# Single mean products, key sums on GpSimd and a new order at the end of a fused attention kernel

## The diff under test

- The mean of the weights becomes one product: VectorE first adds the two halves of the weights (`add_halves`). The bias row is spread among the first filler matmuls. The load of `tokw` moves from ScalarE's queue to the head of SyncE's.
- ScalarE places the text rows before the exponential of tile 3; VectorE makes the logits of chunk 3 before its statistics.
- The text keys are summed on GpSimd. The sums of tiles 4 and 5 come after the first query product; the second query product, its exponential and its epsilon come after those of tile 7.
- At the end, the low-rank product is made tile by tile and copied by ScalarE; the roots are spread from their column, broadcast as the weights of a product with the identity; `b2` is added by GpSimd; up products use seven banks, and all stand before the down products; VectorE writes all three results.

```diff
-SCORES = [..., ("k", 8), ("q", 0), ("q", 1), ("k", 6), ("k", 7)]
+SCORES = [..., ("k", 8), ("q", 0), ("k", 6), ("k", 7), ("q", 1)]
-POOLED = 6
+POOLED = [0, 1, 2, 3, 4, 5, 8]
-        R_BANK, X2_BANK, P_BANK, ROOT_BANK, U_BANK, F_BANK = [0, 3, 1], [2, 6, 7], 4, 5, 2, [6, 7, 4, 5]
+        R_BANK, X2_BANK, P_BANK, ROOT_BANK = [0, 3, 1], [2, 6, 7], 4, 5
+        F_BANK, U_BANK, Y2_BANK = [0, 3, 1, 2, 6, 7, 4], 5, [3, 1, 2]
 # SyncE; the same load is taken from ScalarE's queue
+            sp.dma_start(tokw[:], tok_w).then_inc(tok_in, 16)
             load_cols(0)
 # GpSimd
+            sum_k(8)
...
+            for t in range(TILES2):
+                r = ROWS2[t]
+                pool.wait_ge(y_copied, t + 1)
+                nc.gpsimd.tensor_tensor(yb[0:r, t, :], y2[0:r, t, :], b2r[0:r, :], ALU.add).then_inc(yb_ready, 1)
 # ScalarE
+            place_txt()
             exp_k(3)
-            place_txt()
...
             exp_k(8)
+            exp_q(0)
             evacuate(3)
-            exp_q(0)
-            exp_q(1)
             exp_k(6)
             exp_k(7)
+            exp_q(1)
...
+            act.wait_ge(p_done, 1)
+            nc.scalar.activation(p_raw[:], ps[:, P_BANK, 0:N2], ACT.Copy).then_inc(p_copied, 1)
...
-            act.wait_ge(y_done, 2)
-            nc.scalar.activation(res[:, 1, :], ps[:, R_BANK[1], 0:D], ACT.Copy).then_inc(fin_ready[1], 1)
 # VectorE
+            def add_halves(dst, raw, loaded, added):
+                dve.wait_ge(loaded, 16)
+                nc.vector.tensor_tensor(dst[:], raw[:, 0, :], raw[:, 1, :], ALU.add).then_inc(added, 1)
...
-            query_eps(1)
...
             ins.then_inc(kvm_ready, 1)
+            query_eps(1)
...
-            dve.wait_ge(p_done, 1)
+            dve.wait_ge(p_copied, 1)
             dve.wait_ge(root_done, 1)
-            nc.vector.tensor_copy(roots[:], ps[:, ROOT_BANK, 0:N2]).then_inc(roots_ready, 1)
-            dve.wait_ge(roots_ready, 1)
-            nc.vector.tensor_tensor(pr[:], ps[:, P_BANK, 0:N2], roots[:], ALU.mult).then_inc(pr_ready, 1)
+            nc.vector.tensor_tensor(pr[:], ps[:, ROOT_BANK, 0:N2], p_raw[:], ALU.mult).then_inc(pr_ready, 1)
 # TensorE
-            keep_busy(14 * P)
+            keep_busy(12 * P)
+            spread_bias()
+            keep_busy(2 * P)
             hidden(0)
-            keep_busy(P)
-            pe.wait_ge(kv_in, 16)
+            keep_busy(2 * P)
+            energies(0)
             pe.wait_ge(warm_set, 1)
-            mean_of(wkv_raw, ps[:, MEAN_BANK, 0:2 * D], 0)
-            energies(0)
-            mean_of(wkv_raw, ps[:, MEAN_BANK, 0:2 * D], 1)
-            spread_bias()
+            mean_of(wkv_sum, wkv_added, ps[:, MEAN_BANK, 0:2 * D]).then_inc(mean_done, 1)
...
-            sums(4)
             project(6)
             turn_queries()
-            sums(5)
             score(8)
             project(7)
             turn(6)
+            qproj(0)
             turn(7)
-            qproj(0)
-            key_sums(kphi[:, slot(TXT_TILE)], TXT, True, False)
+            sums(4)
+            sums(5)
             sums(8)
-            pe.wait_ge(ksum_ready, POOLED)
-            key_sums(ksum, P, False, False)
-            qproj(1)
-            keep_busy(2 * P, 1)
             score(6)
-            keep_busy(2 * P, 1)
+            pe.wait_ge(ksum_ready, len(POOLED))
+            key_sums(ksum, P, True, False)
             score(7)
             sums(6)
             key_sums(kphi[:, slot(6)], P, False, False)
+            qproj(1)
             sums(7)
             key_sums(kphi[:, slot(7)], P, False, True)
...
+            def low_rank(t):
+                pe.wait_ge(y2T_ready, t + 1)
+                for k in range(KD):
+                    ins = nc.tensor.matmul(ps[:, P_BANK, own_cols(t)], u1c[:, k, :], y2T[:, k, own_cols(t)], start=k == 0, stop=k == KD - 1)
+                if t == TILES2 - 1:
+                    ins.then_inc(p_done, 1)
...
+                ins = nc.tensor.matmul(ps[:, ROOT_BANK, own_cols(t)], rs2[0:r, t:t + 1].to_broadcast([r, P]), idn[0:r, 0:r], start=True, stop=True)
...
+            keep_busy(P, IDLE2_BANK)
+            turn_y(0)
+            turn_y(1)
+            keep_busy(P, IDLE2_BANK)
+            low_rank(0)
+            turn_y(2)
+            low_rank(1)
+            low_rank(2)
+            keep_busy(3 * P, IDLE2_BANK)
             for t in range(TILES2):
                 spread_root(t)
-            add_bias(1)
-            add_bias(2)
+            keep_busy(2 * P, IDLE3_BANK)
...
-            up_pair(0)
-            up_pair(2)
-            up_pair(4)
-            down_pair(0)
-            up_pair(6)
-            down_pair(2)
-            down_pair(4)
-            down_pair(6)
+            for i in range(FT):
+                if i >= len(F_BANK):
+                    pe.wait_ge(gelu_ready, i - len(F_BANK) + 1)
+                up(i)
+            for i in range(FT):
+                pe.wait_ge(gelu_ready, i + 1)
+                down(i)
```

More of the change, by code:

```diff
@@ L77 @@
 SCALE_OF = {e: i for i, e in enumerate(SCALES)}
-SCORES = [("k", 0), ("k", 1), ("k", 2), ("k", 3), ("k", 4), ("k", 5), ("k", 8), ("q", 0), ("q", 1), ("k", 6), ("k", 7)]
+SCORES = [("k", 0), ("k", 1), ("k", 2), ("k", 3), ("k", 4), ("k", 5), ("k", 8), ("q", 0), ("k", 6), ("k", 7), ("q", 1)]
 TURN_OF = {e: i for i, e in enumerate(SCORES)}
@@ L140, in build @@
         wq = sb("wq", [P, KD, D])
+        wkv_sum = sb("wkv_sum", [P, 2 * D])
+        wq_sum = sb("wq_sum", [P, D])
+        u1_sum = sb("u1_sum", [P, P])
         orf = sb("orf", [P, P])
@@ L194, in build @@
         ve2 = sb("ve2", [P, TILES2])
+        yb = sb("yb", [P, TILES2, D])
+        p_raw = sb("p_raw", [P, N2])
         rs2 = sb("rs2", [P, TILES2])
-        rdiag = sb("rdiag", [P, TILES2, P])
         y2 = sb("y2", [P, TILES2, D])
@@ L199, in build @@
         pr = sb("pr", [P, N2])
-        roots = sb("roots", [P, N2])
         act_ff = sb("act_ff", [P, FT, N2])
@@ L217, in build @@
         KVT_BANK, DEN_BANK, NUM_BANK = [1, 2], [6, 7], [4, 5]
-        R_BANK, X2_BANK, P_BANK, ROOT_BANK, U_BANK, F_BANK = [0, 3, 1], [2, 6, 7], 4, 5, 2, [6, 7, 4, 5]
-        IDLE2_BANK = 5
+        R_BANK, X2_BANK, P_BANK, ROOT_BANK = [0, 3, 1], [2, 6, 7], 4, 5
+        F_BANK, U_BANK, Y2_BANK = [0, 3, 1, 2, 6, 7, 4], 5, [3, 1, 2]
+        IDLE2_BANK, IDLE3_BANK = 5, 2
         ids_in, idn_in, tok_in, row_in, kv_in, txtb_in, orf_in, out_in, qry_in, rest_in = (sem(n) for n in (
@@ L228, in build @@
         orf_ready = sem("orf_ready")
-        roots_ready = sem("roots_ready")
+        wkv_added, wq_added, u1_added = sem("wkv_added"), sem("wq_added"), sem("u1_added")
+        yb_ready, p_copied = sem("yb_ready"), sem("p_copied")
         u1_mean_done, u1_centred = sem("u1_mean_done"), sem("u1_centred")
@@ L244, in build @@
         wo_done, y_copied, y_turned, y2T_ready = (sem(n) for n in ("wo_done", "y_copied", "y_turned", "y2T_ready"))
-        rdiag_ready, root_done, p_done, pr_ready, ff_done, gelu_ready = (sem(n) for n in (
-            "rdiag_ready", "root_done", "p_done", "pr_ready", "ff_done", "gelu_ready"))
+        root_done, p_done, pr_ready, ff_done, gelu_ready = (sem(n) for n in (
+            "root_done", "p_done", "pr_ready", "ff_done", "gelu_ready"))
         u_done, u_ready, y_done = sem("u_done"), sem("u_ready"), sem("y_done")
@@ L351, in sum_k @@
                 pool.wait_ge(phi_ready, TURN_OF["k", g] + 1)
[L352 to L355, removed]
+                r, before = ROWS[g], POOLED.index(g)
+                a = kphi[:, 0, :, :, 0:P] if before == 1 else ksum[0:r]
+                if before >= 2:
+                    pool.wait_ge(ksum_ready, before)
+                nc.gpsimd.tensor_tensor(ksum[0:r], a, kphi[0:r, slot(g), :, :, 0:P], ALU.add).then_inc(ksum_ready, 2 if before == 1 else 1)
             def residual_rows():
@@ L382, in _ @@
                 nc.gpsimd.tensor_tensor(rs2[0:r, t:t + 1], ve2[0:r, t:t + 1], mhalf[0:r, 0:1], ALU.pow).then_inc(rstd2_ready, 1)
+            pool.wait_ge(rest_in, 16)
+            for t in range(TILES2):
+                r = ROWS2[t]
+                pool.wait_ge(y_copied, t + 1)
+                nc.gpsimd.tensor_tensor(yb[0:r, t, :], y2[0:r, t, :], b2r[0:r, :], ALU.add).then_inc(yb_ready, 1)
         @block.scalar
@@ L386, in _ @@
             act.dma_start(ids[:], ids_in_dram).then_inc(ids_in, 16)
-            act.dma_start(tokw[:], tok_w).then_inc(tok_in, 16)
             act.dma_start(brow[:], kv_b).then_inc(row_in, 16)
@@ L507, in _ @@
                 act.wait_ge(ff_done, i + 1)
-                nc.scalar.activation(act_ff[:, i, :], ps[:, F_BANK[i % 4], 0:N2], ACT.Gelu_apprx_tanh,
+                nc.scalar.activation(act_ff[:, i, :], ps[:, F_BANK[i % len(F_BANK)], 0:N2], ACT.Gelu_apprx_tanh,
                                      bias=b1f[:, FORDER[i]:FORDER[i] + 1]).then_inc(gelu_ready, 1)
-            act.wait_ge(y_done, 2)
-            nc.scalar.activation(res[:, 1, :], ps[:, R_BANK[1], 0:D], ACT.Copy).then_inc(fin_ready[1], 1)
```

(71 more changed lines are left out.)

## The computation

```python
h = _L0_tok_ref(x, tok_W1, tok_b1, tok_W2, tok_b2)      # x * softmax over an axis of length 1, of tanh(x @ W1 + b1) @ W2 + b2
h = concatenate([h, one_hot(x_txt) @ txt_w], axis=1)    # 2 x (1024 + 32) x 256
# attention of x = layernorm(h), 16 heads of 16, m = 64 features
q, k, v = split(x @ Wq.T + bq), split(x @ Wk.T + bk), split(x @ Wv.T + bv)
phi(x) = (exp(x @ orf.T / d_k**0.25 - sum(x*x) / (2 * sqrt(d_k))) + 1e-6) / sqrt(m)
kv, ksum = einsum("bhlm,bhld->bhmd", phi(k), v), sum(phi(k), axis=2)
h = h + ((phi(q) @ kv) / (phi(q) . ksum)) @ Wo.T + bo
# feed-forward of x = layernorm(h)
h = h + gelu((x @ U1) @ V1 + b1) @ U2 @ V2 + b2
```

## Baseline

| what | value |
|---|---|
| time, median of 3 runs | 92.89 us (90.34 to 94.16) |
| profiled execution's own time | 90.84 us |
| its span on the slowest core (core 2); all cores | 89.0 us; 85.3 to 89.0 us |
| mean granted TensorE clock, cores 0 to 7 | 0.981, 1.0, 0.962, 1.0, 1.0, 0.998, 1.0, 1.0 |
| busy: TensorE, VectorE, ScalarE, GpSimd | 79.6, 34.8, 30.7, 23.0 us |
| chain that ended last | PE 77%, DMA 7%, ACT 5%, DVE 4%, issue 3% |

### One profiled run, no edit

One profiled execution on the slowest core, in us unless ns is written; L12 is line 12 of the kernel. 1 busy time (PEld: TensorE's weight loads), 2 busy tenths in 40 slices (PEclk: granted clock), 3 DMA queues, 4 the chain that ended last, 5 costly groups with the idle time before them and its releaser, 6 DMA issues.

```text
span 89.0 us, 1868 instructions; the slowest of 8 cores (85.3 to 89.0 us)
## 1 busy us (share of the span) xinstructions
PE 79.6 (89%) x774; PEld 49.5 (56%) x774; DVE 34.8 (39%) x117; ACT 30.7 (35%) x57; POOL 23.0 (26%) x30
## 2 busy tenths in 40 slices
PE   5997999999999979789999979779599979979980
PEld 5995436545884836747756446566246447333430
DVE  0030289858237867556203023300467083300041
ACT  0600222032674403140464444444138160173210
POOL 2051003011003219999999400000000043000000
PEclk9999999999999999999999999999999999955589
DMA  0899997899600000000000000000000000000003
GB/s 17 147 279 305 160 119 103 235 401 316 264 21 4 7 0 0 0 0 7 0 0 0 0 7 0 0 4 7 0 0 7 0 0 0 0 0 0 0 0 122
DMA packets 2810, 5.64 MB, mean 63 GB/s; under 512 B 457, under 2 KB 1233, under 8 KB 2674
## 3 DMA queue, kind: packets, MB, share of 16 engines
q1 hardware_dynamic: 2320, 5.19, 21.8%
q0 software_dynamic: 48, 0.13, 1.8%
q10 hardware_dynamic: 434, 0.20, 1.1%
HBM read 5.25 MB, written 0.27 MB: 62 GB/s over the span
## 4 chain that ended last, share of the span: by engine, by line
PE 77%; DMA 7%; ACT 5%; DVE 4%; issue 3%; ACTq 0%; DVEq 0%
PE ps L809 17%; DMA tokw<-in_tok_w 7%; PE ps L904 7%; PE ps L909 5%; PE ps L775 5%; PE ps L1103 4%; PE ps L930 4%; PE ps L1099 4%; PE ps L1056 3%; PE ps L764 3%; PE ps L830 2%; ACT kphi L434 2%; PE ps L1026 2%; PE ps L859 2%; PE ps L781 2%
## 5 line engine op out<-in xcount | busy, mean ns | idle before, releaser
L809 PE MATMUL ps<-wkv,xT 128*128 128x512 f32 x32 | 15.7, 609 | 0.5 <-DVE lg L571 0.5
L434 ACT ACTIVATE kphi<-ps 128x1024 f32<-128x1024 f32 (+1 forms) x9 | 9.2, 1026 | 15.6 <-PE ps L909 15.6
L757 PE MATMUL ps<-ones 128*128 128x128 f32 x42 | 8.6, 374 | 1.0 <-POOL ones L330 1.0
L347 POOL TENSOR_TENSOR rs<-vw,mhalf 128x2 f32<-128x2 f32 (+1 forms) x5 | 3.4, 673 | 23.5 <-DVE vw L585 23.5
L757 PEld LDWEIGHTS ps<-ones 128*128 128x128 f32 x42 | 7.8, 279 | 1.9 <-POOL ones L330 1.0
L809 PEld LDWEIGHTS ps<-wkv,xT 128*128 128x128 f32 x32 | 5.5, 190 | 6.0 <-issue 3.7
L355 POOL TENSOR_TENSOR ksum<-ksum,kphi 128x1024 f32<-128x1024 f32 x4 | 8.7, 2175 | 0.4
L600 DVE SCALAR_TENSOR_TENSOR kvt<-ps,sc,bkv 128x512 f32<-128x512 f32 x8 | 5.9, 749 | 7.0 <-PE ps L809 6.9
L382 POOL TENSOR_TENSOR rs<-ve,mhalf 128x1 f32<-128x1 f32 (+1 forms) x3 | 1.7, 564 | 22.8 <-DVE ve L722 22.8
L904 PE MATMUL ps<-orf,ks 32*128 32x128 f32 x128 | 5.8, 296 | 1.0 <-ACT qphi L438 0.5
L904 PEld LDWEIGHTS ps<-orf,ks 32*128 32x128 f32 x128 | 4.3, 185 | 4.3 <-issue 2.8
(11 more groups left out here) (129 smaller groups left out, 118.2 us busy)
## 6 DMA issues: line engine op xcount, KB each, us to landing
restw<-in_rest_w SPq DMA_DIRECT2D x1, 1220.0 KB, 11.0
xT<-in_xcol SPq DMA_DIRECT2D x4, 256.0 KB, 9.3
xh<-in_xrow SPq DMA_DIRECT2D x4, 256.0 KB, 10.7
kvw<-in_kv_w SPq DMA_DIRECT2D x1, 512.0 KB, 7.0
qryw<-in_qry_w SPq DMA_DIRECT2D x1, 384.0 KB, 12.7
outw<-in_out_w SPq DMA_DIRECT2D x1, 384.0 KB, 8.2
out<-res SPq DMA_DIRECT2D x2, 128.0 KB
tokw<-in_tok_w ACTq DMA_DIRECT2D x1, 129.5 KB, 6.5
```

What stands on the lines that cost most here:

```text
L434: nc.scalar.activation(by_pair, ps[0:r, S_BANK:S_BANK + PPH, 0:KD * P].rearrange("p j (k m) -> p j k m", k=KD), ACT.Exp).then_inc(phi_read ...
L757: nc.tensor.matmul(ps[:, bank, 0:P], ones[:], ones[:], start=True, stop=True)
L809: ins = nc.tensor.matmul(ps[:, rotation_bank(e), 0:2 * D], halves(xT_chunk(CHUNK_OF[g]))[:, k, tile_cols(g)], wkv[:, k, :], start=k == 0, ...
```

## Timing with the edit

New time over old: 0.9705, so faster.

| | before | after |
|---|---|---|
| median time | 91.98 us (90.34 to 94.16, 4 runs) | 88.20 us (87.88 to 89.44, 4 runs) |
| profiled execution's own time | 90.84 us | 87.88 us |
| span of the slowest core; all cores | 89.0 us; 85.3 to 89.0 us | 86.1 us; 83.7 to 86.1 us |
| busy: TensorE, VectorE, ScalarE, GpSimd | 79.6, 34.8, 30.7, 23.0 us | 75.2, 36.6, 30.1, 27.2 us |

The kernel is faster: the ratio is 0.9705, with a 95% interval of 0.9629 to 0.9781. That is 2.7 us (88.20 / 0.9705 = 90.9); the medians differ by 3.8 us, because the ratio leaves disturbed executions out.

A forecast was written before the change was run, and what follows sets the result against it. TensorE was taken to bound the kernel, 79.6 of 89.0 us busy, so work taken off it or moved into waits should return nearly in full. The terms sum to 5.6 us: 92.9 - 5.6 = 87.3 us, range 84.4 to 90.4.

The forecast's parts named there:

- the sums of tiles 4 and 5: Attention stage, second half: these sums, 0.58 us each, move into the wait for the exponentials; gain 1.1 us.
- the query exponential and the text key sum: Attention stage: the second query exponential, 1.06 us with TensorE waiting, leaves the chain; 1.2 us with the text key sum gone.
- text rows placed earlier: Middle: text rows placed before an exponential instead of behind it; the 0.90 us wait becomes about 0.1, gain 0.8 us.
- single mean products for the queries and U1: Middle: half of the 0.87 us query mean goes, with half of the U1 mean; gain 0.5 us.
- The strongest way to the slow side: TensorE pauses around the last exponentials, the clock halves, matmuls behind cost 6 to 7 us more; about 94 us; slower: 0.04.
- the forecast's own case: The slow-side case: TensorE pausing around the last exponentials and the clock halving from there, costing 6 to 7 us.
- The end: Path to the product: the 0.43 us copy of the roots, the diagonals and a bias matmul leave it; gain 0.9 us.
- The seven banks: Up products: with seven banks they no longer wait 0.55 us for a Gelu; gain 0.7 us.
- ScalarE's Gelus bound the stage: Up products' stage: once the wait for a Gelu is gone, ScalarE's eight Gelus set its length; within the 0.7 us term.
- The front: First mean loses one of two matmuls, 0.97 us; filler and bias row still precede the first layer, centring follows; gain 0.4 us.

## Review

### Why the prediction was right in its total and wrong in its parts

The forecast was 87.3 us, faster, from a sum of 5.6 us saved. The time came to 88.20 us, inside the range of 84.4 to 90.4, and the change was faster. The ratio to the kernel before, 0.9705, makes it some 2.7 us, about half of the sum. That the time came so near is in part luck: the sum was 2.9 us too large, and the 92.9 us that it was taken from were 2.0 us above the 90.9 us of the ratio. The errors of the parts were not small either, and they pulled against each other. On the core whose clock was full in both traces the whole saving was 4.3 us; the slowest cores of the changed kernel had lost some of that to a lower clock.

**The main cause of the gain is the new order of the second half of the attention stage.** The second query product, its exponential and its epsilon come after those of tile 7, the text keys are summed on GpSimd, and the sums of tiles 4 and 5 stand behind the first query product. With that part alone put back the kernel took 91.17 us, a ratio of 1.0058 to the kernel before, where the full change took 88.20 us. The forecast gave it 1.2 us for the query exponential and the text key sum, and 1.1 us for the sums of tiles 4 and 5, together 2.3; it measured 3.0 us by the times, and 3.09 us on a core at full clock. The first mechanism was right: the wait for the second query exponential, 1.13 us with its issue times, left the chain, and no wait for its epsilon came. The second was not as told: the sums of tiles 4 and 5 are still in the chain, in one stretch of 1.59 us with the text's, where the three had taken 0.58, 0.58 and 0.44 us. What left it instead were two products for the key sums, 1.13 us, one of them gone to GpSimd and one moved behind the score of tile 6, into the wait for an exponential, and the wait of 0.83 us for VectorE's projected tile 7, in which the first query product now stands. The forecast did not name that wait. This is read from the two traces; only the whole bundle was put back in a run.

**The step that failed is the middle: text rows placed earlier, 0.8 us, and single mean products for the queries and U1, 0.5 us.** (A single mean product means that VectorE adds the two halves of a weight, so that TensorE needs one matmul for its mean and not two.) The same stretch of TensorE, from the score of tile 3 to the projection of the text rows, became 1.85 us longer (5.21 to 7.06 us on a full-clock core), a miss of 3.2 us. The two matmuls that were saved, 0.44 and about 0.23 us, were paid for with an addition on VectorE ahead of the U1 mean. Its inputs are both in SBUF, and it was issued while GpSimd's sum of key features ran. It takes 0.28 us by itself and took 1.74 us there; the small scale ahead of it took 2.31 us instead of 0.16. TensorE stood idle for 3.0 us. The forecast said that centring would wait on the mean less early, and did not ask who fed the mean. With GpSimd's first sum made to wait for the addition, and VectorE untouched, both operations fell to 0.16 and 0.28 us, the stretch to 3.81 us and the kernel to 85.61 us. That stretch is 1.40 us shorter than in the kernel before, where 1.3 us were forecast: the savings were there, and the step left out was what VectorE and GpSimd do to each other. With the addition moved ahead of GpSimd's first sum the kernel took 84.07 us.

The held operation could have been seen before: the kernel before already had a scale of 128x2 elements that took 2.31 us where others of its size took 0.16, issued 0.07 us behind the start of GpSimd's first sum of 2.36 us. The changed kernel put a second such operation behind it, on the path. This agrees with the Trainium skill, "SBUF — State Buffer", section "Who interferes with whom": a VectorE instruction with two SBUF inputs contends with a GpSimd instruction that reads SBUF, the contention is an exclusive lock, and the order of issue decides which of the two blocks. Here each of the two was issued behind a sum of GpSimd; the scale ended with it, 35.98 against 35.97 us, and the addition 0.15 us behind the next. The same section says that a VectorE instruction with at most one SBUF input, outside the two-port modes, does not contend. In the run with the addition moved, the two centrings of query weights, each with one input in PSUM, took 0.41 us each within a GpSimd sum of 2.18 us, and 0.42 us each in the changed kernel outside such a sum, which agrees too.

**The hole cost a second time through the clock.** The strongest way to the slow side was named as a halved clock after a pause around the last exponentials. It came some 15 us earlier and for a short time, on five of the eight cores: with TensorE busy 1.80 of 4 us from 36 us on, the granted clock of core 3 was 0.65 over the next 4 us, part of it at 1.2 GHz, and the stretch from the text projection to the score of tile 4 took 3.63 us where a core at full clock took 2.05. Up to the normalisers four of the five took 24.2 to 24.3 us, and the three with a full clock 22.7 us. With the addition moved, all eight cores stayed at full clock there. With GpSimd made to wait instead, the forecast's own case came about: TensorE waited 1.74 us for GpSimd's last sum among the last exponentials, and on six of eight cores the clock fell from 52 to 60 us, to 0.85 and then 0.72 of full on core 1. From the text projection to the normalisers these cores took 25.2 to 25.3 us, the two at full clock 23.9 us, so that the fall cost 1.4 us and not the forecast 6 to 7. The Trainium skill, "TensorE: Matmul & The Clock Gate", section "Part 1: The HAM clock gate", says that activity releases the throttle and that idleness brings it back; the cores named here agree, while cores 0 to 2 of the changed kernel kept their clock behind the same hole.

**The end was forecast as 0.9 us shorter up to the first up product and became 0.57 us longer** on the full-clock core (7.80 to 8.37 us). The copy of the roots, the diagonals and the bias did leave the path, but new filler matmuls of 0.42, 0.22 and 0.77 us stood on it; the forecast had counted them only as a help to the clock. Without these five the kernel took 87.08 us and the stretch 7.44 us. That is still only 0.36 us shorter than before; the output projection itself had become 0.20 us longer (2.98 to 3.18 us), and the rest stays open.

**The seven banks did what was expected, by the size.** From the first up product to the last products the time fell by 0.73 us, where 0.7 was forecast; all sixteen records of the up products run in 2.05 us without a wait. The forecast let ScalarE's Gelus bound the stage from then on. They do not: on the full-clock core the up and the down products follow each other in the chain, 2.00 and 2.56 us, with no Gelu between them.

**The front**, up to the first projection, was given 0.4 us, for the single mean product and the bias row. From the first layer to the first projection the full-clock core gained 0.41 us, just that. But it gained 1.96 us up to the score of tile 3. Of the rest 0.90 us is an earlier start: this core's first layer had waited for its weights until 8.9 us. Another core's had started at 6.8 us; with the load at the head of its queue all start at 6.9 to 8.0 us, and the mean of the eight cores went only from 7.9 to 7.7 us. The last 0.65 us stand between the first projection and the score of tile 3, where TensorE had waited 0.52 us for VectorE's logits, and waits no more since they are made earlier. The forecast had no term for that, nor for a filler of 0.64 us that left its place ahead of the output projection. No run tests these apart; they are read from the traces.

### What to carry to other kernels

When work moves from a saturated engine to an idle one, follow its result back and ask what the new engine shares at that moment, not only how busy it is. An operation whose longest duration is many times its median may be held up by another engine, as here, and is worth explaining before anything is put behind it. Reordering work into waits paid 3.0 us here; in the middle, removing matmuls at the price of a feed from VectorE lost time until the feed was moved, by one line, ahead of the engine that held it up. Filler matmuls are to be priced on the path like any others.

### What was not expected of the hardware

- VectorE's multiplication of 128x2 f32, both inputs in SBUF, took 2.31 us while a GpSimd addition of 128x1024 ran, and 0.16 us without it; the two end within 0.01 us of each other.
- The hold is not only for two inputs: with GpSimd's sums delayed, the query epsilon, a scalar addition over 128x1056 f32 from SBUF to SBUF, took 1.57 us beside one of them. In the changed kernel, where none ran beside it, it took 0.71 us.
- The clock fell on five of eight cores behind the same hole and not on the other three, though TensorE was busy only 1.28 of 4 us on cores 0 and 1. Why these were spared is not shown.
